# Experts on each token's two chosen ones alone, through a DRAM region per expert

**Profile.** One profiled execution on the slowest core, in us unless ns is written; L12 is line 12 of the kernel. 1 busy time (PEld: TensorE's weight loads), 2 busy tenths in 40 slices (PEclk: granted clock), 3 DMA queues, 4 the chain that ended last, 5 costly groups with the idle time before them and its releaser, 6 DMA issues.

```text
span 1937.6 us, 36220 instructions
## 1 busy us (share of the span) xinstructions
PE 1755.4 (91%) x12400; PEld 1190.6 (61%) x12400; DVE 1389.8 (72%) x3786; ACT 1025.8 (53%) x2875; POOL 682.4 (35%) x742
## 2 busy tenths in 40 slices
PE   5866999989898999989989899998989899898987
PEld 3544765657665676656756576565766667665754
DVE  5965876687758877678776887668776777767434
ACT  2633855348453684427744386544855358453823
POOL 3622325423353233433344332542325423341023
PEclk6987999989999998989999999998999999999989
DMA  6102000010002100020000200002000100000000
GB/s 174 22 1 55 2 1 1 26 36 1 1 2 41 20 2 1 1 60 2 2 1 1 61 2 1 1 18 44 1 1 1 41 16 2 2 1 6 1 1 6
DMA packets 29206, 31.91 MB, mean 16 GB/s; under 512 B 2528, under 2 KB 26080, under 8 KB 28768
## 3 DMA queue, kind: packets, MB, share of 16 engines
q1 hardware_dynamic: 29024, 29.60, 6.2%
HBM read 21.20 MB, written 8.39 MB: 15 GB/s over the span
## 4 chain that ended last, share of the span: by engine, by line
PE 69%; DVE 18%; issue 5%; ACT 3%; DMA 2%; SPq 1%; POOL 0%; DVEq 0%; ACTq 0%
PE psb L730 8%; PE psa L510 7%; PE psb L659 7%; PE psa L498 7%; PE psb L715 7%; PE psb L635 6%; PE psb L719 6%; PE psb L650 3%; PE psb L696 3%; PE psa L479 3%; PE psa L482 2%; DMA ks<-qk_parts 2%; PE psb L678 2%; DVE p1T L1159 1%; DVE res_b L1170 1%
## 5 line engine op out<-in xcount | busy, mean ns | idle before, releaser
L416 POOL TENSOR_TENSOR pwin<-prob,second_sb 128x288 f32<-128x288 f32 (+1 forms) x256 | 199.8, 781 | 804.2 <-ACT prob L749 800.1
L455 POOL TENSOR_TENSOR q<-p1T,ups 128x512 f32<-128x512 f32 (+1 forms) x192 | 251.7, 1314 | 361.7 <-ACT ups L866 175.3
L749 ACT ACTIVATE prob<-psa,negmax 128x128 f32<-128x128 f32 (+1 forms) x480 | 249.0, 523 | 200.8 <-DVE negmax L935 198.9
L730 PEld LDWEIGHTS psb<-w_sb,q 128*128 128x128 f32 (+1 forms) x1536 | 197.2, 203 | 63.8 <-issue 59.8
L498 PE MATMUL psa<-first_sb,prob 128*128 128x128 f32 x1200 | 226.3, 288 | 6.6 <-ACT prob L749 3.1
L730 PE MATMUL psb<-w_sb,q 128*128 128x128 f32 (+1 forms) x1536 | 207.5, 289 | 24.0 <-DVE res_b L1170 24.0
L1159 DVE SCALAR_TENSOR_TENSOR p1T<-p,psb 128x512 f32<-128x512 f32 (+1 forms) x192 | 130.8, 682 | 127.8 <-ACT p L860 112.2
L510 PE MATMUL psa<-probT,vp 128*32 128x128 f32 x2560 | 197.2, 285 | 25.5 <-DVE probT L997 20.7
L931 DVE TENSOR_TENSOR psa<-psa,corr 128x256 f32<-128x256 f32 (+1 forms) x240 | 109.4, 456 | 143.4 <-PE psa L482 137.0
L715 PE MATMUL psb<-yT,w_sb 128*128 128x512 f32 (+1 forms) x384 | 209.1, 627 | 0.0
L719 PE MATMUL psb<-yT,w_sb 128*128 128x512 f32 (+1 forms) x384 | 205.9, 619 | 1.7 <-DVE p1T L1159 1.7
(11 more groups left out here) (188 smaller groups left out, 2944.3 us busy)
## 6 DMA issues: line engine op xcount, KB each, us to landing
qk_parts<-parts SPq DMA_DIRECT2D x16, 384.0 KB, 2.8
qs<-qk_parts SPq DMA_DIRECT2D x96, 64.0 KB
ks<-qk_parts SPq DMA_DIRECT2D x96, 64.0 KB
w_sb<-in_w SPq DMA_DIRECT2D x2, 1408.0 KB, 14.4
x_sb<-in_x SPq DMA_DIRECT2D x8, 256.0 KB, 2.9
out<-y SPq DMA_DIRECT2D x8, 256.0 KB, 2.4
w_sb<-in_w SPq DMA_DIRECT2D x2, 512.0 KB, 18.4
wq_sb<-in_wq SPq DMA_DIRECT2D x1, 512.0 KB, 6.2
```

The source lines that it names most:

```text
L416: pool.tensor_tensor(pwin[:, p % 2, :, w0:WG, :], prob[:, p % 2, :, n - (WG - w0) * R:n].rearrange("p h (w r) -> p h w r", r=R), near[:, w ...
L455: pool.tensor_tensor(hT[0:kn, e % 2, k, :], hs[0:kn, i % 2, :], ups[0:kn, i % 2, :], ALU.mult).then_inc(hT_ready, 1)
L730: ins = pe.matmul(psb[:, XB, P * t:P * t + P], hT[0:kn, e % 2, k, P * t:P * t + P], w2_sb[0:kn, e, k, :], start=(k == 0), stop=(k == len(K ...
L749: act.activation(prob[:, p % 2, par, 0:n], scores_at(b, p)[:, par, 0:n], ACT.Exp, bias=negmax[:, p, par:par + 1], accum_out=rowsum[:, t, h ...
```

**Old kernel.**

- median of 3 runs: 1942.62 us (1933.88 to 1943.49)
- profiled execution, own time: 1939.39 us
- its span: 1937.6 us
- TensorE (PE) busy: 1755.4 us, 91%
- VectorE (DVE) busy: 1389.8 us, 72%
- ScalarE (ACT) busy: 1025.8 us, 53%
- GpSimd (POOL) busy: 682.4 us, 35%
- mean granted TensorE clock: 0.946 of full speed

**Computes.**

```python
def _moe_forward(x, Wg, W1, W2, W3):          # T = 4096 rows, D = 128, E = 8 experts, H = 352
    logits = xt @ Wg.T
    scores = jax.nn.softmax(logits, axis=-1)
    w, idx = jax.lax.top_k(scores, 2)
    w = w / (w.sum(axis=-1, keepdims=True) + 1e-20)
    cw = jnp.zeros((T, E), xt.dtype).at[jnp.arange(T)[:, None], idx].add(w)
    h = jax.nn.silu(jnp.einsum('td,ehd->teh', xt, W1)) * jnp.einsum('td,ehd->teh', xt, W3)
    out = jnp.einsum('teh,edh->ted', h, W2)
    y = jnp.einsum('te,ted->td', cw, out)

x = _layernorm(x + attention(x))     # 16 heads of 8, relative positions, causal
x = _layernorm(x + time_mix_ffn(x))
x = _layernorm(x + attention(x))     # 8 query heads of 128, one key/value head, causal
x = _layernorm(x + _moe_forward(x))
```

**Patch.** The router's choice now steers the work. For each batch a small matmul over the 0/1 choices counts, for each row, how many rows before it chose the same expert; with the expert's region of 512 rows this gives the row's two slots. GpSimd scatters the normalised rows to these slots of a DRAM buffer with eight indirect DMAs (four blocks of 128 rows, twice). VectorE works out from the counts which expert and which 128 rows each of 15 tiles has; whatever the counts are, 15 tiles hold them. Each tile is loaded by SyncE at an address from a register, transposed, multiplied by both projections of its expert (352 columns each, the weights' columns chosen by a register), gated, transposed back in three pieces, projected down and stored over its rows. In the next turn, eight indirect DMAs gather each row's two results, and VectorE adds them with their weights and normalises. The last batch's tiles use the banks of both halves in turn, while its attention now uses `psb` alone. Two DRAM buffers are zeroed at the start. The lines that the change removes are those of the steps `hid`, `up`, `down` and `add` above; the diff is cut to the added ones, with some waits left out. SyncE gets an order as well, the orders of all engines are new (the line of TensorE's with its longest run of layer a is shown), some steps of layer a are cut finer, and some tiles share memory with others.

```diff
--- before.py
+++ after.py
...
+TILES = 2 * N // P + E - 1
+ROWS = -(-((E - 1) * N + P * TILES) // N) * N
+STEPS = 2 * N // P
...
+    b5 a41 b6 a4 b1 a1 b1 a2 b1 a2 b2 a1 b2 a2 b2 a2 b2 a1 b2 a2 b3 a1 b1 a2 b2 a2 b1 a1 b1 a1 b2 a1 b2 a1 b11 a7 b5
...
+SYNC_ORDER = """
+    a175 b192 a3 b10"""
...
+        w13_sb = sb("w13_sb", [P, E * 2 * HF])
+        w2_sb = sb("w2_sb", [P, len(KT), E * C])
...
+        sent = [nc.dram_tensor(f"sent{g}", (ROWS, C), F32, kind="Internal").ap() for g in range(2)]
...
+        def combine(b):
...
+            return [("mgather", (b, t)) for t in range(TT)] + [("mln1", (b, i)) for i in LN] + [("mout", b)]
...
+        def steps_b(b):
...
+            steps = [("in", 0), ("kv", 0)] + [("q", h) for h in range(H1)] + [("first", i) for i in range(3)]
+            late = combine(b - 1) if b else [("none", 0)] * len(combine(0))
+            for w in range(U1):
+                steps += [("score", w), ("turn", w), ("use", w)]
+                if w >= 3 and w % 2:
+                    steps += late[0:1]
+                    late = late[1:]
+            steps += [("last", 0)] + [("wo", t) for t in range(TT)] + [("res", 0)] + [("ln0", i) for i in LN]
+            steps += [("in", 1)] + [("gate", i) for i in range(5)] + [("slot", i) for i in range(3)]
+            first = TILES * b
+            steps += [("mmeta", b), ("mxin", first)]
+            for n in range(first, first + TILES + 3):
+                for kind, m in (("mhid", n), ("mturn", n - 1), ("mxin", n + 1), ("mdown", n - 2)):
+                    if first <= m < first + TILES:
+                        steps.append((kind, m))
+            return steps
...
+            return psb[:, w % 2]
 
         def turned1_at(b, w):
...
+            return psb[:, TB]
...
+        def expert_banks(n):
...
+            return psa if n >= TILES * (NB - 1) and n % 2 else psb
...
+        def bank_turn(n):
...
+            return n - (2 if n >= TILES * (NB - 1) + 2 else 1)
...
+            sp.wait_ge(zero_set, 1)
+            for g in range(2):
+                for r in range(0, ROWS, ZBLOCK):
+                    n = min(ZBLOCK, ROWS - r)
+                    sp.dma_start(sent[g][r:r + n].rearrange("(p k c) d -> p k (c d)", p=P, c=N // C),
+                                 zeros[:].unsqueeze(1).broadcast_to([P, n // (P * N // C), N])).then_inc(zeroed, 16)
...
+            def step_a(b, kind, i):
+                if kind == "pre" and b and i == 0:
+                    sp.wait_ge(x_free, b)
+                    sp.wait_ge(xT_mm, 2 * b - 1)
+                    sp.dma_start(x_sb[:], x[b:b + 1].rearrange("b (t p) c -> p (b t) c", p=P)).then_inc(x_in, 16)
+                if kind == "pre" and b and i == 3:
+                    stack(b)
...
+            def step_b(b, kind, i):
+                if kind == "mxin":
+                    if i == TILES * b:
+                        sp.wait_ge(sent_in[b % 2], 16 * 2 * TT * (b // 2 + 1))
+                        sp.wait_ge(where_ready, b + 1)
+                    for n in range(i if i == TILES * b else i + 2, min(i + 3, TILES * (b + 1))):
+                        if n >= 4:
+                            sp.wait_ge(mT_mm, n - 3)
+                        k = n - TILES * b
+                        at[k] = sp.value_load(where[0:1, 2, k:k + 1], min_val=0, max_val=ROWS - P)
+                        sp.dma_start(xt[:, n % 4, :], sent[b % 2][bass.ds(at[k], P)]).then_inc(xt_in[n % 4], 16)
+                if kind == "mdown":
+                    sp.wait_ge(yt_ready, i + 1)
+                    sp.dma_start(sent[b % 2][bass.ds(at.pop(i - TILES * b), P)], yt[:, i % 4, :]).then_inc(made_out[i % 4], 16)
+                if kind == "mout":
+                    sp.wait_ge(y_ready, TT * (i + 1))
...
+                if kind == "slot" and i == 2:
+                    pool.wait_ge(zeroed, 32 * -(-ROWS // ZBLOCK))
+                    pool.wait_ge(rows_ready, 2 * (b + 1))
...
+                    for k in range(2):
+                        for t in range(TT):
+                            pool.indirect_dma_start(sent[b % 2], bass.IndirectOffsetOnAxis(ap=rows[:, b % 2, k, t:t + 1], axis=0),
+                                                    x3[:, b % 2, t, :], None).then_inc(sent_in[b % 2], 16)
+                if kind == "mhid":
+                    pool.wait_ge(hs_ready, i + 1)
+                    pool.wait_ge(up_ev, i + 1)
+                    if i >= 2:
+                        pool.wait_ge(gT_mm, i - 1)
+                    pool.tensor_tensor(gg[:, i % 2, :], hs[:, i % 2, :], up[:, i % 2, :], ALU.mult).then_inc(g_ready, 1)
+                if kind == "mgather":
...
+                    c, t = i
+                    if t == 0:
+                        for k in range(4):
+                            pool.wait_ge(made_out[k], 16 * ((TILES * (c + 1) + 3 - k) // 4))
+                    u = TT * c + t
+                    if u >= 2:
+                        pool.wait_ge(summed, 2 * (u - 1))
+                    for k in range(2):
+                        pool.indirect_dma_start(found[:, u % 2, k, :], None, sent[c % 2],
+                                                bass.IndirectOffsetOnAxis(ap=rows[:, c % 2, k, t:t + 1], axis=0)).then_inc(found_in[u % 2], 16)
...
+                if kind == "slot" and i == 0:
...
+                    pe.wait_ge(gate_s, units(b, NGATE, 18))
+                    pe.matmul(psb[:, XB, E * TT:E * (2 * TT + 1)], before[:], picked[:].rearrange("p t e -> p (t e)"),
+                              start=True, stop=False)
+                    for t in range(TT):
+                        ins = pe.matmul(psb[:, XB, E * (TT + t + 1):E * (2 * TT + 1)].rearrange("p (t e) -> p t e", e=E), ones_b[:],
+                                        picked[:, t, :].unsqueeze(1).broadcast_to([P, TT - t, E]), start=False, stop=(t == TT - 1))
+                    ins.then_inc(slot_mm, 1)
...
+                if kind == "mxin":
+                    pe.wait_ge(where_ready, b + 1)
+                    pe.wait_ge(xt_in[i % 4], 16 * (i // 4 + 1))
+                    if bank_turn(i) >= 0:
+                        pe.wait_ge(mT_ev, bank_turn(i) + 1)
...
+                        pe.wait_ge(gT_ev, i - 1)
+                    pe.transpose(expert_banks(i)[:, TB, 0:P], xt[:, i % 4, :], ident[:]).then_inc(mT_mm, 1)
+                if kind == "mhid":
+                    pe.wait_ge(mT_ev, i + 1)
+                    at = pe.value_load(where[0:1, 0, k:k + 1], min_val=0, max_val=2 * HF * (E - 1))
+                    if bank_turn(i) >= 0:
+                        pe.wait_ge(hs_ready, bank_turn(i) + 1)
+                        pe.wait_ge(up_ev, bank_turn(i) + 1)
+                    for w in range(2):
+                        pe.matmul(expert_banks(i)[:, w, 0:HF], mT[:, i % 2, :], w13_sb[:, bass.ds(at + HF * w, HF)],
+                                  start=True, stop=True).then_inc(up_mm, 1)
+                if kind == "mturn":
+                    pe.wait_ge(g_ready, i + 1)
+                    pe.wait_ge(mT_ev, min(i + 2, TILES * (b + 1)))
...
+                    for j, (k0, kn) in enumerate(KT):
+                        ins = pe.transpose(expert_banks(i)[0:kn, TB, P * (j + 1):P * (j + 2)], gg[:, i % 2, k0:k0 + kn], ident[:])
+                    ins.then_inc(gT_mm, 1)
+                if kind == "mdown":
+                    at = pe.value_load(where[0:1, 1, k:k + 1], min_val=0, max_val=C * (E - 1))
+                    pe.wait_ge(gT_ev, i + 1)
+                    if bank_turn(i) >= 0:
+                        pe.wait_ge(yt_ready, bank_turn(i) + 1)
+                    for j, (k0, kn) in enumerate(KT):
+                        ins = pe.matmul(expert_banks(i)[:, XB, 0:P], gT[0:kn, i % 2, j, :], w2_sb[0:kn, j, bass.ds(at, C)],
+                                        start=(j == 0), stop=(j == len(KT) - 1))
+                    ins.then_inc(y_mm, 1)
...
+                if kind == "mxin":
+                    act.wait_ge(mT_mm, i + 1)
...
+                    act.activation(mT[:, i % 2, :], expert_banks(i)[:, TB, 0:P], ACT.Copy).then_inc(mT_ev, 1)
+                if kind == "mhid":
+                    act.wait_ge(up_mm, 2 * i + 1)
+                    if i >= 2:
...
+                    act.activation(th[:, i % 2, :], expert_banks(i)[:, 0, 0:HF], ACT.Tanh, scale=0.5).then_inc(tanh_done, 1)
+                    act.wait_ge(up_mm, 2 * i + 2)
+                    if i >= 2:
+                        act.wait_ge(g_ready, i - 1)
+                    act.activation(up[:, i % 2, :], expert_banks(i)[:, 1, 0:HF], ACT.Copy).then_inc(up_ev, 1)
+                if kind == "mturn":
+                    act.wait_ge(gT_mm, i + 1)
+                    if i >= 2:
...
+                    act.activation(gT[:, i % 2, 0:2, :].rearrange("p k c -> p (k c)"), expert_banks(i)[:, TB, P:3 * P],
+                                   ACT.Copy)
+                    act.activation(gT[0:KT[2][1], i % 2, 2, :], expert_banks(i)[0:KT[2][1], TB, 3 * P:4 * P],
```

(94 more changed lines are left out.)

321 lines of the change are left out of this document (156 added, 165 removed).

**Effect.** New time over old: 1.151, so slower.

The kernel after takes 2235.4 us (median of 4 runs, 2227.32 to 2242.07) against 1943.05 us beside it: 1.151 times the time of before (95% interval 1.146 to 1.157), 292 us more.

The account below looks back on a forecast made before the run. TensorE was taken to bound steady turns; each saves 28 - 5 - 12 = 11 to 20 us, about 110 over seven turns, and the tail adds 20: net -90, 1852 us, range 1765 to 1955.

Parts of the forecast that it names:

- TensorE bounds the steady turns: In steady turns of the kernel before, TensorE is the limit: busy 216.4 of 233 us, VectorE 176.9.
- A tile needs 2.3 us of TensorE, 28 us a batch are saved: Expert stage: 15 tiles of 2.3 us, 34.5 us, replace 62.7 us of removed work, saving TensorE some 28 us per batch.
- Register loads cost 5 us a turn: Register loads ahead of matmuls add 5 us a turn to the path, a figure no profile row prices.
- 41 steps alone idle TensorE for 12 us: While rows are scattered, eight attention pairs run alone, each about 4 us against 2.5 of TensorE work: 12 us idle.
- The last batch ends 20 us later: Tail: 28 us of work go, about 48 us of scatters, store, reload, gathers and two-bank attention come: 20 us later.
- The way it could be slower: Scatters and gathers over 3 us each on GpSimd's queue stall attention's window products every turn: 1985 us; slower given 0.20.

**Why the prediction was wrong.**

The forecast was 1852 us, 90 less; the measured time is 2235.4 us, 292 more. A turn is one batch's second attention and experts (layer b) woven with the next batch's first attention, layer a, whose attention goes through 32 pairs (two heads on 128 rows each: scores, softmax, product with the values). **The main cause: in the kernel after TensorE waits, and it waits mostly for layer a's pairs, which the new order takes out from under the second attention. In a steady turn TensorE's busy time hardly changed (213.2 us before, 209.2 after), and its idle time rose from 15.6 to 54.2 us; all but 2 us of that lies ahead of the end of the pairs, which come 34.6 us later (176.7 us after the turn's start before, 211.3 after). That is the whole growth of the turn, 228.8 to 263.4 us.** Three parts of the loss were undone one by one:

- **The new order holds layer a back.** TensorE has done 79 of layer a's steps instead of 99 by the attention's output projection, to have work for the wait for the scattered rows. With the order ahead of the first tile alone put back, the kernel took 2127 us, 108 less. With layer a alone held back like that in the kernel before, it took 2127 us instead of 1946. The second attention hides these steps: 63 matmuls fewer made it 0.8 us shorter on the kernel before. Moved behind the router there, they made the expert stage 29 us longer.
- **Register loads ahead of the matmuls.** With fixed weight columns the kernel took 2137 us, 98 less; a tile of the last batch then took 3.30 us instead of 4.56. In the steady turn looked at, most of this gain, 5.8 of 8.0 us, lies behind the end of the pairs.
- **The rows' trip through DRAM.** At one and the same order, with fixed columns, leaving out scatters and tile loads saved 63 us.

All three undone gave 1987 us, 248 of the 292 us. That kernel is 44 us above before and 135 above the forecast, though it has the smaller matmul work: in its fourth turn the tiles take 74.6 us instead of the experts' 107.3, but the stretch between router and first tile is still 29.7 us instead of 3.5, and the attention 105.5 instead of 95.8. This rest wasn't taken apart; in it are the slots and the tile table on VectorE, the stores, gathers and the merge in the next attention, and the last batch's attention with two score banks (74.6 us to its output projection instead of 66.4).

Point by point:

- *TensorE bounds the steady turns.* This is the step that failed: it was carried over to the kernel after. Of the kernel before it was nearly right: up to the end of layer a's pairs TensorE was busy 169.0 of 176.7 us. After the change it was busy 166.9 of 211.3 us there, and the products of layer a's pairs alone waited 29.7 us a turn for VectorE instead of 4.2. The sum took a saving of TensorE work as a saving of time, less 17 us for register loads and idle time; measured, TensorE idles 38.6 us more in the turn.
- *A tile needs 2.3 us of TensorE, 28 us a batch are saved.* The size of a tile was about right: with fixed columns a tile of the last batch shows 3.30 us from one to the next with 0.75 us idle before its transpose. The tile stage got 21.5 us shorter in the steady turn. But TensorE's busy time fell by only 4.0 us a turn, at a mean clock of 0.87 instead of 0.98.
- *Register loads cost 5 us a turn.* Mis-sized: the 98 us saved without them are 12 us a batch. Each costs about 0.63 us. The Trainium skill, in "DMA: Bandwidth & Descriptors", section "Latency and other measured facts", puts the floor of a `tensor_load` at about 600 ns, and the 0.63 us agree with that.
- *41 steps alone idle TensorE for 12 us.* Mis-sized, and more: in the 52 us of this stretch TensorE was idle 21 us, at a clock of 0.60. And shortening the stretch gave nothing: with 20 of the steps moved to among the tiles it was 13 us shorter, the tiles 16 us longer, and the kernel took 2250 us. The larger cost was that these pairs no longer ran under the attention. The order was read as a filling of a gap and never as work taken from elsewhere.
- *The last batch ends 20 us later.* Mis-sized: 56 us. The attention takes 73.7 us to its output projection instead of 66.4, router to first tile 26.5 us instead of 1.7, the tiles 79.6 us instead of 69.6 (their first 22 us at a clock of 0.53, and with 30 register loads), and from the last tile to the end it is 22.7 us instead of 8.9.
- *The way it could be slower: scatters and gathers of over 3 us each stall layer a on GpSimd's queue, 1985 us.* The direction was right and the mechanism wasn't: a scatter takes GpSimd 0.96 us, one comes every 1.27 us, and the whole trip ahead of the tiles was worth 63 us.

The half clock, which the profile shows so plainly, isn't shown to be a main cause: with extra matmuls in the stretch, whose result nobody reads, its clock rose from 0.60 to 0.93, and the kernel took 2213 us, 23 less. The extra matmuls take TensorE time themselves, so the clock's own price stays open; an estimate puts it at 55 us or less for this stretch in seven turns, since all other matmuls in it took 7.9 us less.

**What to carry to other kernels.**

Where two layers are woven into in-order queues, an engine's saved work is saved time only while that engine stays the limit: ask what it will wait for once the work is gone, and when the other layer's steps can end. Steps put in a gap have to come from somewhere: if they ran hidden before, keeping them back for the gap can cost more than they fill. Here each tile whose weights were chosen at run time paid for two register loads in the matmul queue, 1.26 us of 4.56, so such work wants large tiles or few of them.

**What the runs showed of the hardware that had not been expected.**

- A register load in TensorE's queue costs 0.63 us, measured as half of what a tile takes longer with two of them (4.56 against 3.30 us). The profile shows 0.80 of these 1.26 us as idle time; most of the rest is that matmuls behind a load no longer start before the group ahead has ended.
- One indirect DMA of 128 rows of 512 bytes holds GpSimd for 0.96 us, lands after 2.2 us (scatter) or 2.5 us (gather), and eight in a row go out 1.27 us apart.
- In the fourth turn TensorE's granted clock fell to 0.50 (1.2 GHz) at 1087 us, behind an idle time of 3.4 us ahead of the router, and stayed there for 51 of the next 61 us; among the tiles, at 1149 us, it came back to 1.00 (2.4 GHz) for 48 us. The Trainium skill, in "TensorE: Matmul & The Clock Gate", Part 1, says that a hardware block sets the clock by how busy the array has been recently; the run with the extra matmuls agrees, with 0.93 instead of 0.60 in the stretch. That so long a stretch at half clock, lifted in this way, gave back only 23 of 2235 us was the surprise.
